# A graph-filter kernel on one core: another order of the first loads, the x W^T products ahead of block 0, one subtraction on another engine, and a reworked last tile

## The edit

In the head, the second half of row block 0 is loaded by the queue of SyncE instead of ScalarE's, behind the transfer of x and W (389 KB), which moves up from behind row block 2; the transfer `first` (the first left operand, the identity and theta, 194 KB) goes to ScalarE's queue behind a Sigmoid. TensorE makes one warming matmul less, and then x W^T ahead of block 0. VectorE makes the remainder of row block 0 in one operation of full width, where GpSimd had made the left half; GpSimd scales the identity (`t0_diag`) instead of ScalarE. The first left operand of step 1 is scaled on VectorE too.

In the tail, the maxima of the last tile are joined by writing those of the first chunk in front of the columns of the second, so that one maximum takes both; the compare and the product that choose the winners become one maximum; the last gathers have 80 rows instead of 128; `fill` keeps TensorE multiplying into an unused bank between the small transposes; the product of the last tile is added last; and the stores are split at other rows.

```diff
-    THIRD = 2 * BANK
+    EIGHTH = 7 * 128
+    STORED = 38
+    PICKS = 80
-    WARM = 11
+    WARM = 10
...
             sp.dma_start(a_ring[:, 0, 0:HALF], adj[0:128, 0:HALF]).then_inc(half_in[0], 16)
-            sp.dma_start(keep[:, PICKED - 256:PICKED - 256 + FIRST], first).then_inc(first_in, 16)
+            sp.dma_start(q[:, 0, 0:XW + C], xw_t).then_inc(xw_in, 16)
+            sp.dma_start(a_ring[:, 0, HALF:N], adj[0:128, HALF:N]).then_inc(half_in[1], 16)
             for k in range(1, RING):
                 load_a(k)
                 load_pair(k)
-                if k == 2:
-                    sp.dma_start(q[:, 0, 0:XW + C], xw_t).then_inc(xw_in, 16)
...
+            sp.wait_ge(normed, T - 2)
+            sp.dma_start(out[0:(T - 2) * 128, :].rearrange("(t p) c -> p t c", p=128),
+                         h[:, 0:T - 2, :]).then_inc(stored, 16)
             sp.wait_ge(normed, T - 1)
-            sp.dma_start(out[0:(T - 1) * 128, :].rearrange("(t p) c -> p t c", p=128),
-                         h[:, 0:T - 1, :]).then_inc(stored, 16)
+            sp.dma_start(out[(T - 2) * 128:(T - 1) * 128, :], h[:, T - 2, :]).then_inc(stored, 16)
...
-            act.dma_start(a_ring[:, 0, HALF:N], adj[0:128, HALF:N]).then_inc(half_in[1], 16)
             act.wait_ge(cleared, 1)
             nc.scalar.activation(unread_gate[:, :], to_rows[:, 0:2], ACT.Sigmoid)
-            for i, part in enumerate((slice(0, HALF), slice(HALF, THIRD))):
+            act.dma_start(keep[:, PICKED - 256:PICKED - 256 + FIRST], first).then_inc(first_in, 16)
+            for i, part in enumerate((slice(0, HALF), slice(HALF, EIGHTH))):
...
-            act.wait_ge(gate_ready, 1)
-            nc.scalar.activation(t0_diag[:, :], ident, ACT.Copy, scale=t_gate[:, 0:1]).then_inc(t0_ready, 1)
             for k in range(1, K):
                 high(k)
-                pair_high(k)
+                if k > 1:
+                    pair_high(k)
...
+            y_products()
             pe.wait_ge(first_hi, 1)
-            pe.wait_ge(part_ready, 2)
-            product(1, 0, at_hi, b_hi, CHUNKS[0:2], start=True)
+            pe.wait_ge(part_ready, 1)
+            product(1, 0, at_hi, b_hi, CHUNKS[0:1], start=True)
             pe.wait_ge(part_ready, 3)
-            product(1, 0, at_hi, b_hi, CHUNKS[2:3], start=True)
+            product(1, 0, at_hi, b_hi, CHUNKS[1:3], start=True)
...
-                if k == 2:
-                    y_products()
...
+            def fill(count):
+
+                for n in range(count):
+                    nc.tensor.matmul(ps[:, 2 * SET:2 * SET + BANK], at_hi[:, 0, 0, :], b_hi[:, 0, 0:BANK],
+                                     start=True, stop=True)
+
+            fill(3)
             pe.wait_ge(evacuated, T - 1)
             pe.wait_ge(scaled, T + 2)
             turn_final(final, final_t_ps)
-            pe.wait_ge(compared, 3)
+            fill(4)
+            pe.wait_ge(compared, 2)
             turn_final(rest, rest_t_ps)
+            fill(2)
...
+            def other_high(k, raw):
+
+                nc.vector.tensor_scalar(at_hi[:, 1 - k, k, :], raw[:, 1 - k, :], rinv_k[:, k:k + 1], t_gate[:, 1:2],
+                                        ALU.mult, ALU.mult).then_inc(first_hi, 1)
...
             dve.wait_ge(part_ready, 3)
-            nc.vector.tensor_tensor(b_lo[:, 0, HALF:N], a_ring[:, 0, HALF:N], b_hi[:, 0, HALF:N].bitcast(f32),
-                                    ALU.subtract).then_inc(lo_full, 1)
+            low(0)
             for k in range(1, K):
                 dve.wait_ge(hi_full, k)
                 inverse_of(k)
+                if k == 1:
+                    dve.wait_ge(pair_in[1], 16)
+                    other_high(1, pair_raw[:, 1, :, :])
...
-                nc.vector.max(part_top[0:p, 8 * n:8 * n + 8], s).then_inc(parts, 1)
+                if n == 1:
+                    dve.wait_ge(parts, 1)
+                    nc.vector.max(top[0:p, m, :], q[0:p, m % QS, c - 8:c + cw]).then_inc(maxed, 1)
+                else:
+                    nc.vector.max(q[0:p, m % QS, CUT - 8:CUT] if n == 0 else late_top[0:p, :], s).then_inc(parts, 1)
 
             def rank_early():
 
                 m, p = T - 1, LAST
-                dve.wait_ge(parts, 2)
-                nc.vector.max(top[0:p, m, :], part_top[0:p, 0:16]).then_inc(maxed, 1)
...
-                nc.vector.tensor_tensor(beats[0:p, :], late, early_up[0:p, :], ALU.is_ge).then_inc(compared, 1)
+                nc.vector.tensor_tensor(winners[0:p, 0:TOP], late, early_up[0:p, :], ALU.max).then_inc(compared, 1)
                 dve.wait_ge(compared, 1)
-                nc.vector.tensor_tensor(winners[0:p, 0:TOP], late, beats[0:p, :], ALU.mult).then_inc(compared, 1)
-                dve.wait_ge(compared, 2)
                 nc.vector.match_replace(rest, winners[0:p, :], final, 0.0).then_inc(compared, 1)
...
+                p = 128 if m < T - 1 else PICKS
                 for j in range(TOP):
                     a = j if m < T - 1 else TOP - 1 - j
-                    pool.indirect_dma_start(picked[:, m % GS, j, :], None, y_dram if m < T - 1 else y_right_dram,
-                                            bass.IndirectOffsetOnAxis(top_at[:, m, a:a + 1], 0)
+                    pool.indirect_dma_start(picked[0:p, m % GS, j, :], None, y_dram if m < T - 1 else y_right_dram,
+                                            bass.IndirectOffsetOnAxis(top_at[0:p, m, a:a + 1], 0)
                                             ).then_inc(gathered[m % GS] if m < T - 1 else last_picked[j], 16)
 
-            pool.wait_ge(part_ready, 1)
-            pool.tensor_tensor(b_lo[:, 0, 0:HALF], a_ring[:, 0, 0:HALF], b_hi[:, 0, 0:HALF].bitcast(f32), ALU.subtract
-                               ).then_inc(first_lo, 1)
+            pool.wait_ge(gate_ready, 1)
+            pool.tensor_scalar(t0_diag[:, :], ident, t_gate[:, 0:1], None, ALU.mult).then_inc(t0_ready, 1)
```

More of the change, by code:

```diff
@@ L99, in program @@
         rstd = sb("rstd", [128, T])
-        part_top = sb("part_top", [128, 8 * len(LAST_CHUNKS)])
+        late_top = sb("late_top", [128, 8])
         early_up = sb("early_up", [128, TOP])
@@ L150, in program @@
             sem("part_ready"), sem("part_summed"), sem("first_sum"), sem("hi_full"))
-        first_hi, first_lo = sem("first_hi"), sem("first_lo")
+        first_hi = sem("first_hi")
         rinv_ready, scale_ready = sem("rinv_ready"), sem("scale_ready")
@@ L206, in load_a @@
                     sp.wait_ge(lo_full, n - RING + 1)
-                    if n == RING:
-                        sp.wait_ge(first_lo, 1)
                 if n >= K:
@@ L230, in load_third @@
                 elif k:
-                    sp.wait_ge(pair_hi, k)
+                    if k > 1:
+                        sp.wait_ge(pair_hi, k - 1)
                     if k < KW:
@@ L279, in _ @@
                 load_at(m)
+            sp.wait_ge(normed, T - 2)
+            sp.dma_start(out[0:(T - 2) * 128, :].rearrange("(t p) c -> p t c", p=128),
+                         h[:, 0:T - 2, :]).then_inc(stored, 16)
             sp.wait_ge(normed, T - 1)
-            sp.dma_start(out[0:(T - 1) * 128, :].rearrange("(t p) c -> p t c", p=128),
-                         h[:, 0:T - 1, :]).then_inc(stored, 16)
+            sp.dma_start(out[(T - 2) * 128:(T - 1) * 128, :], h[:, T - 2, :]).then_inc(stored, 16)
             sp.wait_ge(normed, T)
-            sp.dma_start(out[(T - 1) * 128:(T - 1) * 128 + EVEN, :], h[0:EVEN, T - 1, :]).then_inc(stored, 16)
-            sp.wait_ge(stored, 48)
+            sp.dma_start(out[(T - 1) * 128:(T - 1) * 128 + STORED, :], h[0:STORED, T - 1, :]).then_inc(stored, 16)
+            sp.wait_ge(stored, 64)
         @block.scalar
@@ L295, in pair_high @@
             def pair_high(k):
-                halves = slice(0, 1 if k == 1 else 2)
                 act.wait_ge(pair_in[k], 16)
                 act.wait_ge(scale_ready, k + 1)
-                nc.scalar.activation(at_hi[:, halves, k, :], pair_raw[:, k, halves, :], ACT.Copy,
+                nc.scalar.activation(at_hi[:, :, k, :], pair_raw[:, k, :, :], ACT.Copy,
                                      scale=b_scale[:, k:k + 1]).then_inc(pair_hi, 1)
-            act.dma_start(a_ring[:, 0, HALF:N], adj[0:128, HALF:N]).then_inc(half_in[1], 16)
             act.wait_ge(cleared, 1)
             nc.scalar.activation(unread_gate[:, :], to_rows[:, 0:2], ACT.Sigmoid)
-            for i, part in enumerate((slice(0, HALF), slice(HALF, THIRD))):
+            act.dma_start(keep[:, PICKED - 256:PICKED - 256 + FIRST], first).then_inc(first_in, 16)
+            for i, part in enumerate((slice(0, HALF), slice(HALF, EIGHTH))):
                 act.wait_ge(half_in[i], 16)
@@ L311, in _ @@
             nc.scalar.activation(t_gate[:, :], th_sb, ACT.Sigmoid).then_inc(gate_ready, 1)
-            nc.scalar.activation(b_hi[:, 0, THIRD:N], a_ring[:, 0, THIRD:N], ACT.Copy).then_inc(part_ready, 1)
-            act.wait_ge(gate_ready, 1)
```

(56 more changed lines are left out.)

## The program it belongs to

```python
def lap(A):
    dinv = 1.0 / jnp.sqrt(jnp.sum(A, axis=-1))
    return A * dinv[:, None] * dinv[None, :]

t = sigmoid(theta)
S = lap(A)
S = I + t[0] * S + t[1] * (S @ S)      # _poly with two terms
S = lap(S)
S = where(rank of S in its row < 4, S, 0)
x = layernorm(x + (S @ x) @ W.T + b, axis=-1)
```

## Where the time went without the edit

| what | value |
|---|---|
| time, median of 3 runs | 237.18 us (236.91 to 238.67) |
| the profiled execution, its own time | 237.28 us |
| its span | 235.5 us |
| PE (TensorE matmul) busy | 225.5 us, 96% |
| DVE (VectorE) busy | 164.2 us, 70% |
| POOL (GpSimd) busy | 147.7 us, 63% |
| ACT (ScalarE) busy | 78.9 us, 34% |
| all waits of PE in the span, by the view of waits | 1.7 + 1.2 + 1.2 + 0.8 + 0.5 us |
| second half of row block 0: VectorE's first operation on it starts | 4.80 us |
| first scaled left operand (L546), 0.80 us | 6.42 us |
| GpSimd's subtraction in row block 0 (L848), 1.61 us | 5.53 us |
| last matmuls of the last tile begin | 226.23 us |
| final stores issued | 233.32 us |

### Profiler output for the unedited kernel

One profiled execution on the slowest core, in us unless ns is written; L12 is line 12 of the kernel. 1 busy time (PEld: TensorE's weight loads), 2 busy tenths in 40 slices (PEclk: granted clock), 3 DMA queues, 4 the chain that ended last, 5 costly groups with the idle time before them and its releaser, 6 DMA issues.

```text
span 235.5 us, 3078 instructions
## 1 busy us (share of the span) xinstructions
PE 225.5 (96%) x1101; PEld 187.4 (80%) x1101; DVE 164.2 (70%) x293; ACT 78.9 (34%) x166; POOL 147.7 (63%) x152
## 2 busy tenths in 40 slices
PE   7799999999999999999999999999999999999961
PEld 2688888888888888888888888888888888866741
DVE  1899976629994397951960898799599439088574
ACT  4666765207306902020590090081072040020010
POOL 0229999953971998900187788887788786604160
PEclk9999999999999999999999999999999999999995
DMA  6999999658994389407405104104100100000031
GB/s 216 388 366 379 337 255 402 209 195 300 334 287 182 118 264 388 174 1 196 206 1 156 22 0 150 22 6 145 28 6 6 28 11 0 17 6 14 11 73 11
DMA packets 13627, 34.79 MB, mean 148 GB/s; under 512 B 3977, under 2 KB 7222, under 8 KB 13616
## 3 DMA queue, kind: packets, MB, share of 16 engines
q1 hardware_dynamic: 11644, 31.89, 39.2%
q0 software_dynamic: 1808, 2.42, 5.3%
q10 hardware_dynamic: 164, 0.35, 0.4%
HBM read 33.70 MB, written 0.96 MB: 147 GB/s over the span
## 4 chain that ended last, share of the span: by engine, by line
POOL 31%; issue 14%; ACT 3%; DMA 1%; DVE 1%; POOLq 1%; ACTq 0%
POOL keep L843 18%; POOL at_lo L830 4%; POOL at_lo L833 3%; ACT at_hi L343 2%; POOL at_raw L782 2%; DMA keep<-y_right_dram,top_at 1%; POOL at_raw L816 1%; POOL at_hi L783 1%; POOL at_hi L785 1%; ACT at_raw L334 1%; POOL at_raw L820 1%; POOLq L58 0%; POOL at_raw L824 0%; DVE h L754 0%; ACT std L362 0%
## 5 line engine op out<-in xcount | busy, mean ns | idle before, releaser
L457 PE MATMUL ps<-b_hi,at_hi 128*128 128x512 f32 (+3 forms) x324 | 84.7, 368 | 0.0
L457 PE MATMUL ps<-b_lo,at_hi 128*128 128x512 f32 (+4 forms) x270 | 73.5, 368 | 0.0
L457 PE MATMUL ps<-b_hi,at_lo 128*128 128x512 f32 (+4 forms) x270 | 73.4, 368 | 0.0
L457 PEld LDWEIGHTS ps<-b_hi,at_hi 128*128 128x128 f32 (+1 forms) x324 | 56.1, 184 | 10.7
L843 POOL DMA_INDIRECT keep<-y_dram,top_at x40 | 43.0, 1075 | 22.1 <-issue 11.1
L457 PEld LDWEIGHTS ps<-b_lo,at_hi 128*128 128x128 f32 (+1 forms) x270 | 46.7, 184 | 8.9
L457 PEld LDWEIGHTS ps<-b_hi,at_lo 128*128 128x128 f32 (+1 forms) x270 | 46.8, 184 | 8.7
L623 DVE SCALAR_TENSOR_TENSOR keep<-a_ring,row_vec 128x1354 bf16<-128x1354 f32 (+1 forms) x22 | 39.2, 1782 | 16.2 <-DMA row_vec<-vec_dram 12.6
L334 ACT ACTIVATE at_raw<-at_raw,b_scale 128x128 f32<-128x128 f32 x87 | 26.3, 390 | 29.4 <-DMA at_raw<-in_adj_t 29.4
L739 DVE SCALAR_TENSOR_TENSOR h<-keep,coef,h 128x64 f32<-128x64 f32 (+1 forms) x44 | 16.0, 363 | 26.2 <-DMA keep<-y_dram,top_at 24.8
L343 ACT ACTIVATE at_hi<-at_raw 128x768 fp32r<-128x768 f32 x8 | 6.8, 846 | 56.5 <-POOL at_raw L820 43.3
(11 more groups left out here) (120 smaller groups left out, 208.3 us busy)
## 6 DMA issues: line engine op xcount, KB each, us to landing
a_ring<-in_adj SPq DMA_DIRECT2D x26, 677.0 KB, 6.2
at_raw<-in_adj_t SPq DMA_DIRECT2D x8, 768.0 KB, 5.0
row_vec<-vec_dram SPq DMA_DIRECT2D x3, 677.0 KB, 3.9
at_raw<-in_pairs SPq DMA_DIRECT2D x11, 128.0 KB, 6.4
a_ring<-in_adj_tail SPq DMA_DIRECT2D x2, 677.0 KB, 8.7
at_raw<-in_adj_t SPq DMA_DIRECT2D x12, 64.0 KB, 6.0
a_ring<-in_adj SPq DMA_DIRECT2D x2, 338.5 KB, 3.8
keep<-y_dram,top_at POOLq DMA_INDIRECT x40, 2.5
```

The costliest lines, as they stand in the source:

```text
L457: mm = nc.tensor.matmul(ps[0:w, base + c:base + c + cw], left[:, b, k, 0:w], right[:, k, c:c + cw], start=(k == 0 and n == 0), stop=(k == ...
```

## Forecast, written ahead of the run

TensorE was taken to bound the kernel, waiting for nothing from its first product to the last tile's end. From 237.2 us, 0.7 for the head and 0.8 for the tail gave 235.7 us, range 234.6 to 236.8.

## On the chip

The edit saved 0.65% of the run time.

| what | before | after |
|---|---|---|
| time, median of 15 runs each | 238.41 us (236.91 to 238.78) | 236.02 us (235.41 to 238.47) |
| ratio after to before | | 0.9935, 95% interval 0.9908 to 0.9962 |
| the profiled execution, its own time and span | 237.28, 235.5 us | 235.46, 233.6 us |
| PE busy | 225.5 us | 227.9 us |
| PE's waits in the span | 1.7 + 1.2 + 1.2 + 0.8 + 0.5 us | 1.2 + 0.3 us |

The executions of the kernel before lie in two groups, about 237.1 and about 238.6 us, and in these 15 runs the second had the most members; so the two medians stand 2.39 us apart, while the means (237.86 and 236.35 us) are 1.5 us apart, the ratio says 0.65%, and the two profiled spans, 235.47 and 233.65 us with their second decimal, differ by 1.8 us. The kernel is faster by less than 1%.

The account below looks back on a forecast made before the run.

Parts of the forecast that it names:

- later start of the second step: Head: step 1 starts 0.6 to 0.8 us late, set against the 1.47 us of the x W^T products.
- the last gathers' gain: Tail: four gathers of 80 rows instead of 128 save an estimated 0.6 us or so, judged from issue times.
- the small product as the new limit of the tail: Tail: after the gathers' gain the small product limits, coming from about 231.0 to 230.4 us.
- TensorE's idle time in the head: Head: the x W^T products fall into idle time, of which 1.68 us stood before the first product.
- The head: From TensorE's start through its first steps: moving the x W^T products gives back about 0.7 us net.
- the first scaled operand: Head: the first left operand, 0.80 us beside GpSimd's subtraction, gets little cheaper beside the scaled identity.
- the full-width remainder: Head: takes 1.56 us instead of 0.85 and makes TensorE wait some 0.4 us in step 0.
- The price of the products: Head: the x W^T products cost TensorE 1.47 us between steps 2 and 3.
- The tail: Work behind the last tile's products: maxima, gathers and small product together give some 0.8 us.
- The joined maxima: Tail: one maximum ahead of the gathers falls away, 0.17 us, or 0.2 with its wait.
- The case for slower: Head and tail: block 0 starts over 1.5 us late, fills delay the last transposes, 238.0 us; slower by over 1%: 0.04.

## Review

### Why the total came near the forecast, and which of its steps failed

The main cause of the gain is that the x W^T products left TensorE's path. TensorE is busy without a break from its first product to the last tile, so what is put between its steps is paid in full. With the products put back between steps 2 and 3, and warming matmuls in the gap that they leave, the scaling of the last tile's last chunk began 1.52 us later and the kernel took 237.31 us, like the kernel before (ratio 1.0011), where the changed kernel has 0.9935. Against this stands a later start of the second step of the first tiles by 0.66 us (11.84 against 11.18). What remained in the two profiled executions was 0.94 us, and it reached the last tile undiminished. The work behind the last tile gave 0.73 us more and the end behind the final stores 0.15 us.

Three steps of the forecast failed. It put the last gathers' gain in a shorter issue (four of 80 rows to save 0.6 us), where the issue fell by 0.04 us each and the landing by 0.5 us. It named the small product as the new limit of the tail, where VectorE was. And it took TensorE's idle time in the head as free room, where that time can cost the full pace behind it.

- **The sum.** A time of 235.7 us was forecast, 1.5 us less, within 1% as the likeliest case. The median was 236.02 us, inside the range, and the ratio 0.9935 also stands for 1.5 us. The gain was clear of the measurement's uncertainty (0.9908 to 0.9962), so "within 1%" was not "no difference". The starting point of the sum, 237.2 us, was too low for these runs: the kernel before had a median of 238.41 us over 15 of them, and the medians stand 2.39 us apart. What makes its longer executions is open. That the gain does not hang on them is seen in another series, where the kernel before had a median of 237.16 us and the changed kernel, with its large store in one, a ratio of 0.994 (0.9923 to 0.9957). That the total came near is in part luck, as the tail's terms were wrong and their sum was right.

- **The head: right in kind, 0.7 us forecast, 0.94 measured.** The later start of the second step was forecast at 0.6 to 0.8 us and measured at 0.66, by errors that cancelled: the second half of row block 0 was in use 1.46 us later (1 us forecast), the first scaled operand took 0.35 us instead of 0.80 with GpSimd's scaling of the identity beside it and no longer its 1.61 us subtraction (little gain forecast), and the full-width remainder made the first step 0.23 us longer (0.4 forecast). In other executions the first product started at 6.89 and 7.17 us with the old order of loads and at 7.68 to 8.23 with the new one, against 7.28 and 7.71 in the two compared here, so 0.94 us is one pair's figure. The price of the products was too small: not only their 1.47 us, but a group of six behind them that takes 1.51 instead of 1.40 us, together 1.57 us.

- **A step that was missed in the head: what the idle time would have cost.** The forecast took the 1.7 us of idle time before the first product as free room. In the changed order of loads it is not free without the products in it: when they were put back alone, 2.03 us of idle time stood there, the groups of six behind it took 2.6, 2.5 and 1.8 us instead of 1.6, 1.4 and 1.5, and the kernel took 238.4 us. The warming matmuls ahead of the gap had run slowly to the last (one every 0.43 us), so the engine had not yet come to its full pace when it fell idle. Seven more warming matmuls in the gap brought the full pace back, 2.3 us of the profiled span and 1.1 us of the median with it. So the products ahead of block 0 also do the work of the warming matmuls. The Trainium skill's page "TensorE: Matmul & The Clock Gate", section "Part 1: The HAM clock gate (the "warmup" mystery)", says that the array runs at half its clock until activity releases it, and that the point of this moves from run to run; the traces agree: in three executions with 11, 16 and 17 warming matmuls these came closer together from 4.64, 5.49 and 7.20 us on, in another with 11 never, and behind the idle time a matmul of the second group took 580 ns against 366. Whether the kernel before loses time that way in some executions was tried with 16 warming matmuls instead of 11, without an answer: 237.1 us with them and 237.11 without, where hardly one execution of either was long. That stays open.

- **The tail: 0.8 us forecast, 0.73 measured, by partly wrong steps.** The joined maxima brought the 0.2 us forecast (2.91 us from the scaling of the second chunk to the first gather, before 3.11). The gathers were said to gain 0.6 us by their shorter issue, from a transfer of 74 rows that is issued in 583 ns against 772. That failed: the issue of a gather fell from 942 to 901 ns only. What 80 rows changed was the landing, 2.3 us instead of 2.8. The step also left out the store of ten tiles (320 KB), which started 1.45 us before the fourth gather and kept the DMA engines 97% busy as it left: the landing took up to 4.0 us with it and at most 3.0 once the last of those tiles was stored by itself, and splitting it in the kernel before shortened the tail from 6.55 to 6.26 us. The Trainium skill's page "DMA: Bandwidth & Descriptors", section "Issuing engines are not separate DMA queues", says that transfers issued by different engines run on the same DMA engines and interleave; the later landing of GpSimd's gathers beside a store that SyncE issued agrees.

- **The new limit of the tail: wrong.** The small product was to be the limit. It was done at 229.50 us, and VectorE came to it at 230.01, behind its own four mixing steps. It took 0.61 us, against 0.91 in the profiled execution of the kernel before, where the granted clock was 0.60 from 230 to 231 us; but in the kernel before with its store split, without the filling matmuls, it also took 0.61 us at a granted clock of 1.00. No run has the change without those matmuls, so what they bring is not shown. That VectorE was the limit is why the gathers' gain was not all worth having: 128 rows instead of 80 lengthened the tail by 0.15 us, and the joined store nothing, although each moves the landing by 0.5 to 1.0 us. The rest of the tail's gain lies in VectorE's order: one operation less in choosing the winners (1.38 us from that choice to the subtraction of the transposes, before 1.61), and mixing without gaps.

- **The final stores: missed.** The span ends 2.00 us after the last stores are issued, before 2.15. In every profiled execution with rows split 38 and 36 it was 1.98 to 2.00 us, in those with 64 and 10 rows 2.15 to 2.16. SyncE's issue of its part takes 0.26 us for 38 rows and 0.52 for 64; the split was not changed alone.

- **The case for slower did not happen.** That case had the first tiles' products start over 1.5 us late and the filling matmuls delay the last transposes. They started later by 0.43 us, and the fills delayed nothing: the last transposes start 0.05 us behind VectorE's replacement of the maxima, after (227.88 and 227.93 us) as before (229.05 and 229.10).

### What to carry to other kernels

When an engine has no waits from its first to its last piece of work, look for small jobs in the middle that can move into the idle time ahead of it: they are worth their full length, less what their own loads delay, and on TensorE they do the work of warming matmuls. Look at more than one profile when a start hangs on a load. Price a gather by its landing as well as by its issue, and look for a large store that leaves just before it. Then ask which queue takes over as the limit, since only the first few tenths of such a gain may count.

### What the runs showed of the hardware that was not expected

- Behind 4.4 us of warming at half pace and 2.03 us of idle time TensorE's products ran at about half pace for two groups and part of a third. In two other executions with warming as slow to its end, 1.1 us of idle time right behind it, and 1.0 us behind it and the small products, were followed by products at full pace; so were 1.7 us in the kernel before, whose warming had sped up at its end. The column of the granted clock read 1.00 throughout.
- A small operation of VectorE, 128 x 128 `tensor_scalar`, took 0.80 us in the three profiled kernels where a subtraction of GpSimd ran beside it, and 0.35 us in the five where a 128 x 128 scaling did.
- GpSimd's indirect gather landed 0.5 us earlier with 80 rows than with 128, while its issue changed by 0.04 us. SyncE's issue of a small store took 0.52 us for 64 rows and 0.26 us for 38, but 0.34 us for 128 rows stored alone, with no store of ScalarE issued at the same time.
